# A selective scan on five engines: inflow products in pairs, and the skip term summed on TensorE

## The chip, the cores and the metric

One Trainium2 chip, eight cores, one program on all of them with no traffic between them. Cores 0 to 3 work on the first image of the batch and cores 4 to 7 on the second. The time is device time in microseconds (us) of the slowest core. All data is float32.

## The reference

Two layers on x of shape (2, 512, 64, 64), each on a group-normalized input and added back. Layer 0 is a Mamba layer: tokens L = 4096, inner width 1024, 16 states.

```python
xs = silu(causal_conv(in_proj_x(xn)) + conv_b)
dt, Bm, Cm = split(xs @ x_proj_w.T)
delta = softplus(dt @ dt_proj_w.T + dt_proj_b)
def step(h, inp):                    # over the tokens, for each of 16 states n
    u_t, d_t, b_t, c_t = inp
    dA = exp(d_t[..., None] * A)
    dBu = (d_t * u_t)[..., None] * b_t[:, None, :]
    h = dA * h + dBu
    y = einsum('bdn,bn->bd', h, c_t)
y = (scan(step) + xs * D_skip) * silu(z)
out = y @ out_proj_w.T
```

Layer 1 is linear attention with 8 heads (softmax of the keys over the tokens). The change leaves it alone.

## The kernel before, in words

Every core computes the whole of layer 0 for its image and a quarter of layer 1's output channels. Layer 0 walks over 8 chunks of 512 tokens. A chunk has 8 channel tiles (j) of 128 channels, and a tile has 16 states (n): 1024 steps in all, each working on 128 x 512 elements. In a step of state n:

- ScalarE computes the decay exp(delta * A) (L563), two steps ahead.
- The inflow du * B, with du = delta * xs, comes from one of three engines. VectorE multiplies du (a copy in PSUM, `du_ps`) with a row of B spread over the partitions (`b_rows`), L812, one step ahead. GpSimd does the same from SBUF (L861), one state per instruction, at the slots in `POOL_INFLOW`. TensorE multiplies the turned du with a diagonal of B (L923), or turns back a du that ScalarE has scaled (L577, L921).
- VectorE runs the recurrence as one scan (L828) with a start value from `carry`. One operand of each scan is in PSUM (one of three banks, `x_ps`) and the other in SBUF.
- h lies in a ring of 12 states, `hs` (`H_RING`). After every second step GpSimd multiplies two states with two rows of C in one instruction of 1024 elements per partition (L877).
- TensorE sums the products over the states into `y_ps` by transposing them through the identity (L1089), five steps later: at step 9 the first five at once, then one in each step. A place of the ring is free again when its state is summed (`n_summed`) and its last column has been copied to `carry` by ScalarE (L549).

When a tile's 16 sums are done, ScalarE copies `y_ps` out (`Y_COPY`, slot 6 of the next tile, L689), TensorE turns it back into a bank of `x_ps` (L892, slot 7), VectorE adds xs * D (L763, `Y_SKIP`, slot 9, in front of scan 9) and GpSimd multiplies by the gate silu(z) (L869, `Y_GATE`). The bank is needed again for the decay of state 11, so ScalarE's exp for 11 waits for L763.

All order is written out by hand. Each engine runs the same loop over chunks, tiles and slots (slot n of a tile is step n), and constants say in which slot other work comes: du (L846, slot 3, GpSimd), softplus (slot 1, ScalarE, with a table load before it and one after it, L670 and L563), the z projection (L1000), the next chunk's norm, input projection (L958), convolution (L733, three operations of VectorE, L739), the output projection of the chunk before (L1053). An engine works strictly in the order of its queue. Within a slot GpSimd first issues its inflow, then the product with C, which waits for scan n.

At the end of a chunk SP stores the next chunk's B and C rows and loads them back spread over 128 partitions, each row when its last user is done.

Of the kernel before, what the change touches and what calls it, by code (L numbers as in the profile page):

```python
# [7 lines left out]
ALU = mybir.AluOpType  # L8
# [20 lines left out]

BY_VECTOR = (2, 7, 12, 14)  # L30
BY_POOL = (3, 5, 8, 11, 15)
BY_TENSOR = (0, 1, 4, 6, 9, 10, 13)
BY_SCALAR = (10, 13)
BY_DIAG = tuple(n for n in BY_TENSOR if n not in BY_SCALAR)
# [3 lines left out]

POOL_INFLOW = {15: 3, 1: 5, 5: 8, 7: 11, 11: 15}
SCALE_LEAD, SCALED_RING = 3, 2  # L40
# [47 lines left out]
DT_MM, SOFTPLUS = 14, 1  # L88
DU, DU_TURN, DU_T, DU_COPY = 3, DU_AFTER - 1, DU_AFTER, 14
Z_MM, Z_TANH, Z_SILU = (5, 6, 6, 8), 10, 13  # L90
Y_COPY, Y_BACK, Y_SKIP, Y_GATE = 6, Y_AFTER - 1, 9, 9

# [70 lines left out]
def mamba_and_linear_attention(nc, x, ln_w, ln_b, in_proj, conv_w, conv_b, x_proj, dt_proj, dt_b, a_log, d_skip,  # L163
# [10 lines left out]
    with outer:  # L174
# [12 lines left out]
        with layer0:  # L187
# [32 lines left out]
            carry = sb("carry", [P, STEPS], layer0)  # L220
            y_turned = sb("y_turned", [P, T], layer0)
            delta = sb("delta", [P, 2, T], layer0)
            du = sb("du", [P, 2, T], layer0)
# [29 lines left out]
            def state(step):  # L253

                return hs[:, step % H_RING, 1:]

            def weighted(step):
# [156 lines left out]
            n_summed = sem("n_summed")  # L414
            y_skip = sem("y_skip")
            gated = sem("gated")
# [39 lines left out]
            with ExitStack() as main:  # L456
# [81 lines left out]
                def scalar_chunk(act, c, scan, front, project):  # L538
                    f = c + 1
                    for j in range(JT):  # L540
                        for n in range(STATE):
# [154 lines left out]
                def vector_chunk(dve, c, scan, front, project):  # L696
                    f = c + 1
                    for j in range(JT):
                        for n in range(STATE):
# [59 lines left out]
                            if n == Y_SKIP and ((scan and j > 0) or (project and j == 0)):  # L759
# [5 lines left out]
                                if not scan:  # L765
                                    dve.wait_ge(y_skip, tile)
                                    dve.wait_ge(zs_ready, tile)
                                    dve.tensor_tensor(xs[:, o % 2, jp, :], xs[:, o % 2, jp, :], zs[:, :],
                                                      ALU.mult).then_inc(gated, 1)

# [30 lines left out]

                            if scan and n + 1 in BY_VECTOR:
                                nn = n + 1
                                v = BY_VECTOR.index(nn)
                                if v == 0:
                                    dve.wait_ge(du_copied, tile + 1)
                                row = BROADCAST.index(nn)
                                if j == 0:
                                    dve.wait_ge(b_loaded[row], 16 * (c + 1))
                                wait(dve, n_summed, step + 2 - H_RING)  # L810
                                wait(dve, carried, carries_done(1 - H_RING))
                                dve.tensor_tensor(state(step + 1), du_ps[:, :], b_rows[:, row, :],  # L812
                                                  ALU.mult).then_inc(dbu_ready, 1)

# [17 lines left out]
                def gpsimd_chunk(pool, c, scan, front, project):  # L832
                    for j in range(JT):
                        for n in range(STATE):
# [13 lines left out]

                            if n in POOL_INFLOW:
                                m = POOL_INFLOW[n]  # L850
                                at = step - n + (m if m > n else STATE + m)
                                to, cb = at // STATE, at // STEPS
                                if scan if m > n or j < JT - 1 else front:
                                    number = N_P * to + BY_POOL.index(m)
                                    row = BROADCAST.index(m)
                                    pool.wait_ge(du_ready, to + 1)
                                    if to % JT == 0:
                                        pool.wait_ge(b_loaded[row], 16 * (cb + 1))
                                    wait(pool, n_summed, at + 1 - H_RING)
                                    wait(pool, carried, (at - H_RING) // CARRIES + 1)  # L860
                                    pool.tensor_tensor(state(at), du[:, to % 2, :], b_rows[:, row, :],  # L861
                                                       ALU.mult).then_inc(dbu_pool, 1)

                            if n == Y_GATE and scan and (j > 0 or project):
                                jp, o = (j - 1) % JT, (c if j > 0 else c - 1)
                                pool.wait_ge(y_skip, tile)
                                pool.wait_ge(zs_ready, tile)
                                settle(pool, pool_fence)
                                pool.tensor_tensor(xs[:, o % 2, jp, :], xs[:, o % 2, jp, :], zs[:, :],  # L869
                                                   ALU.mult).then_inc(gated, 1)  # L870
                            if scan and n % 2 == 1:
# [8 lines left out]
                def tensor_chunk(pe, c, scan, front, project):  # L880
                    f = c + 1
                    for j in range(JT):
                        for n in range(STATE):
# [197 lines left out]
                            for ns in (*SUMS.get(n, ()), *SUMS.get(n + STATE, ())):  # L1081
# [615 lines left out]
```

## Time and profile before

| | |
|---|---|
| time, median of 3 runs (lowest, highest) | 2209.87 us (2205.64, 2244.26) |
| the profiled execution: time; span of its slowest core | 2203.18 us; 2201.5 us (core 3) |
| spans of the eight cores; their granted TensorE clock | 2177.6 to 2201.5 us; 0.977 to 0.982 |
| busy: PE, DVE, POOL, ACT | 89%, 85%, 81%, 70% |
| layer 0's loop of 1024 scans | from 113 to about 1932 us |
| the last projection and the add, then layer 1 | to 1958 us, to 2201.5 us |

PE is TensorE, PEld its weight loads, DVE VectorE, ACT ScalarE, POOL GpSimd, SP SyncE. Busy time is the time in which at least one instruction of the engine was under way. Matmuls are pipelined, so PE's busy time counts the tail of each isolated group too.

### The profile page before, as it was taken

The numbers are of one execution on the slowest core, as the hardware profiler recorded it, in microseconds if no ns is written. First come the engines' busy times: TensorE is split into PE (matmuls) and PEld (weight loads), VectorE is DVE, ScalarE is ACT, GpSimd is POOL, SyncE is SP. The second block draws the span as 40 slices with busy tenths as digits, with TensorE's granted clock in tenths as the row PEclk, the third lists the DMA queues.
The fourth block names the chain that finished last, engine by engine and source line by source line (L and its number), as shares of the span: only waits on it lengthen the run. The fifth ranks groups of instructions, "written<-read, shape, count | busy, mean of one in ns | idle before, by whom it ended". The sixth has DMA issues, their size and how long they took to land. (4 is left out here: it accounts for less than half of the span.)

```text
span 2201.5 us, 32436 instructions; the slowest of 8 cores (2177.6 to 2201.5 us)
## 1 busy us (share of the span) xinstructions
PE 1957.4 (89%) x10710; PEld 1396.5 (63%) x10710; DVE 1872.8 (85%) x2040; ACT 1544.9 (70%) x2897; POOL 1780.4 (81%) x1057
## 2 busy tenths in 40 slices
PE   2778898999899989999899999999999899879999
PEld 1356665666666666666566666666666666658787
DVE  4589998999899989999899999999999999942464
ACT  1478777777777778778777777788777777633462
POOL 1079898888989898889898999899888999944472
PEclk9889999999999999999999999999999999989999
DMA  9040025100610061004300241015100710060001
GB/s 289 12 110 1 1 53 141 34 15 2 173 53 15 2 173 39 29 1 105 108 29 1 49 145 40 9 22 172 34 15 2 226 39 15 7 209 1 1 1 39
DMA packets 88868, 132.95 MB, mean 60 GB/s; under 512 B 24092, under 2 KB 46236, under 8 KB 88316
## 3 DMA queue, kind: packets, MB, share of 16 engines
q1 hardware_dynamic: 85532, 124.58, 19.9%
q10 hardware_dynamic: 3168, 6.29, 1.0%
q8 instruction: 86, 1.41, 0.3%
q14 instruction: 82, 0.67, 0.1%
HBM read 118.46 MB, written 12.39 MB: 59 GB/s over the span
## 5 line engine op out<-in xcount | busy, mean ns | idle before, releaser
L877 POOL TENSOR_TENSOR hs<-hs,c_rows 128x1024 f32<-128x1024 f32 x512 | 1117.8, 2185 | 128.4 <-DVE hs L828 109.6
L828 DVE TENSOR_TENSOR_SCAN hs<-bank,carry,hs 128x512 f32<-128x512 f32 x576 | 711.1, 1264 | 27.0 <-POOL hs L861 14.2
L1089 PEld LDWEIGHTS bank<-identity,hs 128*128 128x128 f32 x4096 | 483.2, 142 | 229.2 <-issue 208.9
L828 DVE TENSOR_TENSOR_SCAN hs<-da,carry,bank 128x512 f32<-128x512 f32 x448 | 564.7, 1270 | 53.2 <-ACT da L563 24.8
L1089 PE MATMUL bank<-identity,hs 128*128 128x128 f32 x4096 | 551.9, 274 | 9.2 <-POOL hs L877 9.2
L563 ACT ACTIVATE bank<-delta,neg_a 128x512 f32<-128x512 f32 x576 | 392.8, 686 | 217.5 <-DVE hs L828 153.9
L861 POOL TENSOR_TENSOR hs<-du,b_rows 128x512 f32<-128x512 f32 x320 | 408.7, 1277 | 34.1 <-issue 14.7
L923 PE MATMUL bank<-b_diag,du_t 128*128 128x128 f32 x2560 | 354.4, 282 | 61.0 <-DVE hs L828 59.8
L563 ACT ACTIVATE da<-delta,neg_a 128x512 f32<-128x512 f32 x448 | 320.8, 716 | 79.5 <-DVE hs L828 78.5
L923 PEld LDWEIGHTS bank<-b_diag,du_t 128*128 128x128 f32 x2560 | 317.6, 195 | 83.8 <-issue 44.2
L958 PE MATMUL bank<-xn,w_in_x 128*128 128x512 f32 x512 | 265.2, 610 | 33.6 <-DVE xs L739 25.0
L1000 PE MATMUL bank<-xn,w_in_z 128*128 128x512 f32 x512 | 254.3, 608 | 0.0
L812 DVE TENSOR_TENSOR hs<-bank,b_rows 128x512 f32<-128x512 f32 x256 | 173.1, 676 | 2.4 <-PE bank L1089 1.4
L1053 PE MATMUL bank<-xs,w_out 128*128 128x512 f32 x350 | 174.5, 593 | 0.4 <-DVE xres L791 0.4
L577 ACT ACTIVATE du_scaled<-du_t,b_turned 128x128 f32<-128x128 f32 x512 | 162.8, 390 | 0.0
L733 DVE SCALAR_TENSOR_TENSOR bank<-raw,w_conv,bank 128x512 f32<-128x512 f32 x180 | 134.7, 749 | 15.6 <-ACT bank L642 11.1
L1000 PEld LDWEIGHTS bank<-xn,w_in_z 128*128 128x128 f32 x512 | 92.8, 196 | 82.3 <-issue 82.3
L958 PEld LDWEIGHTS bank<-xn,w_in_x 128*128 128x128 f32 x512 | 84.5, 195 | 72.0 <-issue 33.4
L921 PE MATMUL bank<-identity,du_scaled 128*128 128x128 f32 x512 | 79.3, 278 | 48.9 <-DVE hs L828 40.4
L846 POOL TENSOR_TENSOR du<-delta,xs 128x512 f32<-128x512 f32 x64 | 81.4, 1272 | 47.9 <-ACT delta L670 47.9
L921 PEld LDWEIGHTS bank<-identity,du_scaled 128*128 128x128 f32 x512 | 58.0, 141 | 81.1 <-issue 69.3
L1552 PE MATMUL l_bank<-x_parts 128*128 128x512 f32 x384 | 98.0, 405 | 1.7 <-ACT x_parts L1373 1.7
(216 smaller groups left out, 2342.5 us busy)
## 6 DMA issues: line engine op xcount, KB each, us to landing
c_rows<-b_and_c_rows SPq DMA_DIRECT2D x64, 512.0 KB, 12.4
b_rows<-b_and_c_rows SPq DMA_DIRECT2D x72, 256.0 KB, 11.9
w_out<-in_out_proj SPq DMA_DIRECT2D x30, 512.0 KB, 3.8
b_diag<-b_diagonals SPq DMA_DIRECT2D x35, 256.0 KB, 7.2
x<-x SPq DMA_DIRECT2D x8, 1024.0 KB, 12.7
xres<-in_x SPq DMA_DIRECT2D x28, 256.0 KB, 7.8
x<-xres SPq DMA_DIRECT2D x28, 256.0 KB, 2.4
xn<-in_x ACTq DMA_DIRECT2D x6, 1024.0 KB, 18.5
```

What stands on the lines that cost most here:

```text
L563: act.activation(da[:, nn % X_RING, :] if nn in BY_TENSOR else x_ps[ring_bank(nn)][:, :], delta[:, jn % 2, :], ACT.Exp, scale=neg_a[:, jn, ...
L577: last = act.activation(du_scaled[:, number % SCALED_RING, q * P:(q + 1) * P], du_t[:, jn % 2, q * P:(q + 1) * P], ACT.Copy, scale=b_turne ...
L812: dve.tensor_tensor(state(step + 1), du_ps[:, :], b_rows[:, row, :], ALU.mult).then_inc(dbu_ready, 1)
L828: dve.tensor_tensor_scan(state(step), decay, inflow, carry[:, STATE * j + n:STATE * j + n + 1], ALU.mult, ALU.add).then_inc(h_ready, 1)
L861: pool.tensor_tensor(state(at), du[:, to % 2, :], b_rows[:, row, :], ALU.mult).then_inc(dbu_pool, 1)
L877: pool.tensor_tensor(hs[:, two, 0:T], hs[:, two, 1:], c_rows[:, n - 1:n + 1, :], ALU.mult).then_inc(hc_ready, 2)
L921: mm = pe.transpose(inflow, du_scaled[:, place, q * P:(q + 1) * P], identity[:, :])
L923: mm = pe.matmul(inflow, du_t[:, jn % 2, q * P:(q + 1) * P], b_diag[:, BY_DIAG.index(nn), q, :], start=True, stop=True)
L958: mm = pe.matmul(in_ps(f, t)[:, :], w_in_x[:, ct, t * P:(t + 1) * P], xn[:, f % 2, ct, :], start=ct == 0, stop=ct == CT - 1)
L1000: mm = pe.matmul(pb[:, :], w_in_z[:, ct, j * P:(j + 1) * P], xn[:, c % 2, ct, :], start=ct == 0, stop=ct == CT - 1)
L1053: mm = pe.matmul(pout[:, :], out_weights(o, ct)[:, k, :], xs[:, o % 2, k, :], start=k == 0, stop=k == JT - 1)
L1089: mm = pe.matmul(y_ps[:, q * P:(q + 1) * P], weighted(STATE * (JT * c + js) + ns)[:, q * P:(q + 1) * P], identity[:, :], start=ns == 0 and ...
```

## The change

The 16 states are dealt out anew. VectorE had 2, 7, 12 and 14 and has 10 and 11. GpSimd had 3, 5, 8, 11 and 15 and has 2, 3, 5, 6, 7, 14 and 15. TensorE had 0, 1, 4, 6, 9, 10 and 13 and has 0, 1, 4, 8, 9, 12 and 13, of which ScalarE scales 9 and 13 (before: 10 and 13). Neighbouring states of VectorE and GpSimd are computed by one instruction of 1024 elements per partition, whose du operand is repeated with a step of zero: (10,11) on VectorE in slot 7; (6,7) in slot 3, (14,15) in slot 11 and the next tile's (2,3) in slot 13 on GpSimd. State 5 stays single, in slot 1. du moves from slot 3 to slot 5.

The skip term is computed by ScalarE (a copy with the scale D, slot 7) and added into `y_ps` by four more transposes on TensorE (slot 13). VectorE then multiplies the turned-back sum in PSUM by the gate in one operation; its add and GpSimd's gate operation are gone.

```diff
-BY_VECTOR = (2, 7, 12, 14)
-BY_POOL = (3, 5, 8, 11, 15)
-BY_TENSOR = (0, 1, 4, 6, 9, 10, 13)
-BY_SCALAR = (10, 13)
+BY_VECTOR = (10, 11)
+BY_POOL = (2, 3, 5, 6, 7, 14, 15)
+BY_TENSOR = (0, 1, 4, 8, 9, 12, 13)
+BY_SCALAR = (9, 13)
...
-POOL_INFLOW = {15: 3, 1: 5, 5: 8, 7: 11, 11: 15}
+POOL_INFLOW = {1: (5,), 3: (6, 7), 11: (14, 15), 13: (2, 3)}
+VECTOR_INFLOW = {7: (10, 11)}
...
-DU, DU_TURN, DU_T, DU_COPY = 3, DU_AFTER - 1, DU_AFTER, 14
+DU, DU_TURN, DU_T, DU_COPY = 5, DU_AFTER - 1, DU_AFTER, 14
...
-Y_COPY, Y_BACK, Y_SKIP, Y_GATE = 6, Y_AFTER - 1, 9, 9
+Y_COPY, SKIP_COPY, Y_BACK, Y_GATE, SKIP_SUM = 6, 7, Y_AFTER - 1, 9, 13
...
-                                    wait(act, y_skip, tile)
+                                    wait(act, gated, tile)
...
+                            if scan and n == SKIP_COPY:
+                                act.wait_ge(xs_ready, tile + 1)
+                                wait(act, n_summed, STATE * tile)
+                                act.activation(skipped[:, :], xs[:, c % 2, j, :], ACT.Copy,
+                                               scale=skip[:, j:j + 1]).then_inc(skipped_ready, 1)
...
-                                dve.scalar_tensor_tensor(xs[:, o % 2, jp, :], xs[:, o % 2, jp, :], skip[:, jp:jp + 1],
-                                                         x_ps[Y_BANK][:, :], ALU.mult, ALU.add).then_inc(y_skip, 1)
...
+                                dve.wait_ge(zs_ready, tile)
+                                dve.tensor_tensor(xs[:, o % 2, jp, :], x_ps[Y_BANK][:, :], zs[:, :],
+                                                  ALU.mult).then_inc(gated, 1)
...
+                            if scan and n in VECTOR_INFLOW:
+                                ms = VECTOR_INFLOW[n]
...
+                                wait(dve, n_summed, step - n + ms[-1] + 1 - H_RING)
+                                wait(dve, carried, carries_done(ms[-1] - n - H_RING))
+                                dve.tensor_tensor(states(step - n + ms[0], len(ms)),
+                                                  du_ps[:, :].unsqueeze(1).broadcast_to([P, len(ms), T]),
+                                                  b_rows[:, row:row + len(ms), :], ALU.mult).then_inc(dbu_ready, len(ms))
...
+                                    wait(pool, n_summed, at + len(ms) - H_RING)
+                                    wait(pool, carried, (at + len(ms) - 1 - H_RING) // CARRIES + 1)
+                                    pool.tensor_tensor(states(at, len(ms)),
+                                                       du[:, to % 2, :].unsqueeze(1).broadcast_to([P, len(ms), T]),
+                                                       b_rows[:, row:row + len(ms), :], ALU.mult
+                                                       ).then_inc(dbu_pool, len(ms))
...
-                            if n == Y_GATE and scan and (j > 0 or project):
...
+                            if scan and n == SKIP_SUM:
+                                pe.wait_ge(skipped_ready, tile + 1)
+                                for q in range(BLOCKS):
+                                    pe.matmul(y_ps[:, q * P:(q + 1) * P], skipped[:, q * P:(q + 1) * P], identity[:, :],
+                                              start=False, stop=False, is_transpose=True, skip_group_check=True)
```

## Rows read from the trace of the kernel before

**Rows 1.** Busy time of the engines in layer 0's loop, stretch by stretch view

```profile
core 3: us, PE busy (x) PEld busy (x) DVE busy (x) ACT busy (x) POOL busy (x), PEclk, DMA share, GB/s
113.00:1932.00 1819.00, 1652.38 (x9407) 1167.02 (x9406) 1695.26 (x1731) 1398.72 (x2649) 1646.21 (x956) 0.98 0.21 57
```

**Rows 2.** The same view, one inner chunk cut at each L763 (a tile each)

```profile
1002.09:1026.55 24.46, 20.93 (x137) 16.12 (x136) 23.46 (x25) 20.55 (x40) 24.46 (x15) 1.00 0.30 54
1026.55:1055.25 28.70, 22.95 (x139) 16.78 (x138) 23.05 (x23) 20.24 (x38) 28.66 (x18) 0.94 0.93 272
1055.25:1089.10 33.85, 31.80 (x169) 21.12 (x167) 30.74 (x29) 25.64 (x45) 27.20 (x16) 1.00 0.14 45
1089.10:1116.86 27.76, 25.24 (x143) 17.72 (x144) 24.00 (x26) 21.46 (x39) 24.71 (x15) 1.00 0.11 39
1116.86:1145.89 29.03, 29.03 (x159) 19.69 (x158) 28.09 (x30) 20.69 (x41) 25.79 (x16) 1.00 0.10 33
1145.89:1174.31 28.42, 26.14 (x154) 18.51 (x153) 28.07 (x30) 22.27 (x46) 24.84 (x15) 1.00 0.08 23
1174.31:1207.27 32.96, 29.18 (x155) 19.89 (x154) 30.84 (x36) 25.72 (x52) 27.00 (x17) 0.95 0.00 1
1207.27:1235.57 28.30, 27.84 (x155) 19.01 (x153) 28.07 (x32) 22.17 (x44) 24.24 (x15) 1.00 0.00 1
sum 233.48, PE 213.11 PEld 148.83 DVE 216.32 ACT 178.74 POOL 206.91; mean PE 26.64 PEld 18.60 DVE 27.04 ACT 22.34 POOL 25.86
```

**Rows 3.** The same view, the last chunk's eight tiles: their sum

```profile
sum 204.90, PE 185.75 PEld 136.63 DVE 188.49 ACT 147.74 POOL 204.62; mean PE 23.22 PEld 17.08 DVE 23.56 ACT 18.47 POOL 25.58
```

**Rows 4.** Groups by line: count, busy us, mean ns, idle before, releasers

```profile
L877 POOL TENSOR_TENSOR hs<-hs,c_rows 128x1024 f32<-128x1024 f32 x512 | 1117.8, 2185 | 128.4 <-DVE hs L828 109.6 <-PE bank L1089 16.4
...
L828 DVE TENSOR_TENSOR_SCAN hs<-da,carry,bank 128x512 f32<-128x512 f32 x448 | 564.7, 1270 | 53.2 <-ACT da L563 24.8 <-issue 10.9 <-ACT bank L563 9.6
...
L861 POOL TENSOR_TENSOR hs<-du,b_rows 128x512 f32<-128x512 f32 x320 | 408.7, 1277 | 34.1 <-issue 14.7 <-DMA b_rows<-b_and_c_rows 9.8 <-PE bank L1089 8.0
...
L563 ACT ACTIVATE da<-delta,neg_a 128x512 f32<-128x512 f32 x448 | 320.8, 716 | 79.5 <-DVE hs L828 78.5
...
L812 DVE TENSOR_TENSOR hs<-bank,b_rows 128x512 f32<-128x512 f32 x256 | 173.1, 676 | 2.4 <-PE bank L1089 1.4 <-issue 0.4
...
L869 POOL TENSOR_TENSOR xs<-xs,zs 128x512 f32<-128x512 f32 x63 | 80.5, 1278 | 14.1 <-DVE xs L763 14.1
...
L763 DVE SCALAR_TENSOR_TENSOR xs<-xs,skip,bank 128x512 f32<-128x512 f32 x64 | 46.9, 733 | 35.6 <-PE bank L892 35.6
...
L680 ACT ACTIVATE bank<-du 128x512 f32<-128x512 f32 x64 | 37.4, 584 | 0.0
...
L705 DVE TENSOR_TENSOR xn<-xn,bank 128x2048 f32<-128x2048 f32 x7 | 16.0, 2288 | 6.8 <-PE bank L933 6.8
```

**Rows 5.** Order of time on DVE: start us, duration us, instruction

```profile
1033.58 0.68 DVE L812 TENSOR_TENSOR hs<-bank,b_rows 128x512 f32<-128x512 f32 x1
1034.18 1.27 DVE L828 TENSOR_TENSOR_SCAN hs<-da,carry,bank 128x512 f32<-128x512 f32 x1
```

**Rows 6.** Order of time on POOL

```profile
1013.85 1.28 POOL L861 TENSOR_TENSOR hs<-du,b_rows 128x512 f32<-128x512 f32 x1
1015.09 2.17 POOL L877 TENSOR_TENSOR hs<-hs,c_rows 128x1024 f32<-128x1024 f32 x1
1017.22 1.27 POOL L861 TENSOR_TENSOR hs<-du,b_rows 128x512 f32<-128x512 f32 x1
```

**Rows 7.** Order of time on PE, without a gap

```profile
1123.18 0.60 PE L1089 MATMUL bank<-identity,hs 128*128 128x128 f32 x4
1123.62 0.60 PE L921 MATMUL bank<-identity,du_scaled 128*128 128x128 f32 x4
```

**Rows 8.** Waits in the whole run: us in total, times, longest

```profile
PE bank L923 <- DVE hs L828: 59.8, 86, 1.5
...
POOL hs L877 <- PE bank L1089: 16.4, 8, 2.7
```

More of the change, by code:

```diff
@@ L221, in mamba_and_linear_attention @@
             y_turned = sb("y_turned", [P, T], layer0)
+            skipped = sb("skipped", [P, T], layer0)
             delta = sb("delta", [P, 2, T], layer0)
@@ L255, in state, with states @@
                 return hs[:, step % H_RING, 1:]
+            def states(step, count):
+                return hs[:, step % H_RING:step % H_RING + count, 1:]
             def weighted(step):
@@ L414, in mamba_and_linear_attention @@
             n_summed = sem("n_summed")
-            y_skip = sem("y_skip")
+            skipped_ready = sem("skipped_ready")
             gated = sem("gated")
@@ L758, in vector_chunk @@
                                                          ALU.mult).then_inc(zs_ready, 1)
-                            if n == Y_SKIP and ((scan and j > 0) or (project and j == 0)):
+                            if n == Y_GATE and ((scan and j > 0) or (project and j == 0)):
                                 jp, o = (j - 1) % JT, (c if j > 0 else c - 1)
                                 dve.wait_ge(y_back, tile)
-                                dve.scalar_tensor_tensor(xs[:, o % 2, jp, :], xs[:, o % 2, jp, :], skip[:, jp:jp + 1],
-                                                         x_ps[Y_BANK][:, :], ALU.mult, ALU.add).then_inc(y_skip, 1)
[L765 to L769, printed above, removed]
+                                dve.wait_ge(zs_ready, tile)
+                                dve.tensor_tensor(xs[:, o % 2, jp, :], x_ps[Y_BANK][:, :], zs[:, :],
+                                                  ALU.mult).then_inc(gated, 1)
                             for number, (ct, _, add_slot) in enumerate(LAST_HALF if scan and not front else ()):
@@ L799, in carries_done @@
                                 return STEPS // CARRIES * c + (slot + back) // CARRIES + 1
[L802 to L805, printed above, removed]
+                            if scan and n in VECTOR_INFLOW:
+                                ms = VECTOR_INFLOW[n]
+                                if ms[0] == BY_VECTOR[0]:
                                     dve.wait_ge(du_copied, tile + 1)
[L807 to L813, printed above, removed]
+                                row = BROADCAST.index(ms[0])
+                                for r in range(row, row + len(ms)) if j == 0 else ():
+                                    dve.wait_ge(b_loaded[r], 16 * (c + 1))
+                                wait(dve, n_summed, step - n + ms[-1] + 1 - H_RING)
[3 more added lines that the diff above has]
+                                                  b_rows[:, row:row + len(ms), :], ALU.mult).then_inc(dbu_ready, len(ms))
                             if scan:
@@ L849, in gpsimd_chunk @@
                             if n in POOL_INFLOW:
-                                m = POOL_INFLOW[n]
+                                ms = POOL_INFLOW[n]
+                                m = ms[0]
                                 at = step - n + (m if m > n else STATE + m)
@@ L853, in gpsimd_chunk @@
                                 if scan if m > n or j < JT - 1 else front:
-                                    number = N_P * to + BY_POOL.index(m)
                                     row = BROADCAST.index(m)
                                     pool.wait_ge(du_ready, to + 1)
[L857 to L862, printed above, removed]
-                            if n == Y_GATE and scan and (j > 0 or project):
[L865 to L870, printed above, removed]
+                                    for r in range(row, row + len(ms)) if to % JT == 0 else ():
+                                        pool.wait_ge(b_loaded[r], 16 * (cb + 1))
+                                    wait(pool, n_summed, at + len(ms) - H_RING)
[4 more added lines that the diff above has]
+                                                       ).then_inc(dbu_pool, len(ms))
                             if scan and n % 2 == 1:
```

## The prediction

> **What bounds the kernel now.** The order of reading: first the busy times over layer 0's loop, then one inner chunk cut into its eight tiles, then the costs of single instructions. Over the loop no engine is full, and three are close together: VectorE 1695 of 1819 us, TensorE 1652, GpSimd 1646; ScalarE has 1399 [rows 1]. A mean doesn't say which one sets the pace, because the load changes from tile to tile. In the chunk cut by tiles [rows 2] the reader should look in each line for the engine whose busy time is nearly the length:
> - Tiles 1 and 2 (24.46 and 28.70 us): GpSimd has no idle time. VectorE idles for 5.6 us in the second.
> - Tile 3 (33.85): TensorE 31.8, VectorE 30.7. Tile 4 (27.76): nobody is full, TensorE leads.
> - Tile 5 (29.03): TensorE is full, VectorE 28.1.
> - Tiles 6, 7, 8 (28.42, 32.96, 28.30): VectorE 28.1, 30.8, 28.1. In 8 TensorE has 27.8 too, in 6 and 7 the next engine is 2 to 4 us lower.
>
> The last chunk has no convolution, and there GpSimd is busy for 204.62 of 204.90 us [rows 3]. So VectorE sets some three tiles in eight, GpSimd two (and all of the last chunk), TensorE one alone and several partly. What VectorE is spared counts in its own tiles only, and there only down to the next engine.
>
> **VectorE.** Instructions overlap a little, so I price them from start to start. An inflow of one state takes 0.60 us [rows 5]. A pair isn't in the trace. Between the product of 512 elements (676 ns) and the one of 2048 with a repeated PSUM operand (2288 ns) [rows 4] a straight line gives 1213 ns for 1024 elements, less the 0.08 of overlap 1.13 us; ends are 1.07 (the slope alone, without any fixed part) and 1.20 (two singles). The skip operation L763 goes (0.73 - 0.08 = 0.65), the gate comes: the same kind as L812, 0.60. Per tile 4 x 0.60 + 0.65 - 1.13 - 0.60 = 1.32 us less, 84 us over 64 tiles.
>
> Not all of it is free time won. State 4 waits in many tiles for ScalarE, which has two table loads around its softplus in slot 1 (24.8 us in the scans' row, [rows 4]). The inflow of state 2, which ran in slot 1, lay under this; where that wait exists, 0.6 of the 1.32 turns into more waiting.
>
> **GpSimd.** From start to start an inflow takes 1.24 us and a product with C 2.13 [rows 6]; gate and du are of the inflow's size [rows 4]. Before: 8 x 2.13 + 7 x 1.24 = 25.7 us per tile, which agrees with the 25.6 of the last chunk [rows 3]. After: 11 x 2.13 + 2 x 1.24 = 25.9, if a pair costs what a product of 1024 elements costs. The repeated du isn't in the trace for this engine. Bounds: 2.13 and 2 x 1.24 = 2.48. I take 2.13, since VectorE's line above holds one repeated operand at no visible extra. So +0.2 us per tile (12 in all), at worst +1.2 (79 in all). du moves two slots back and lies behind one product more; its next user, the turn on TensorE, comes in slot 10. That is three products later, some 6 us, so I cost it at nothing. If that cover were gone, the inflows of states 0 and 1 would wait for du_t.
>
> On this engine the Trainium skill speaks against the change: "GPSIMD Engine Reference", section "When to use GPSIMD", puts elementwise work on VectorE and calls GpSimd about twice as slow with two inputs. The trace agrees (1277 against 676 ns [rows 4], 1.9 times). What follows from it as a mechanism is the second rival.
>
> **TensorE.** Four transposes from start to start take 0.44 us [rows 7]: +28 us over 64 tiles, on an engine that is full in tile 5 and has 27.8 of 28.3 in tile 8. Their input is ready six slots earlier, so no wait. The other inflows keep their number (seven, five by diagonals).
>
> **ScalarE.** The skip copy is from SBUF to SBUF with a scale, as the exp into `da`: 0.72 us; the cheaper end is 0.58, L680 into PSUM [rows 4]. 46 us in all, on the engine with the most room (22.3 of 29 us in a mean tile, [rows 2]). It comes in slot 7, one slot ahead of nothing that VectorE is short of. du_scaled now shares slot 6 with the copy of y; the turn-back has three scans of 1.27 us to hide under [rows 4], 3.8 us against the 2.6 of exp, scaling and copy (my estimate from lines of that size: 0.7, four quarters of 0.3, 0.6). The exp of state 11 waits for the gate where it waited for the skip operation, at the same place.
>
> **Waits and queues.** Pairs need two free places in the ring at once. (14,15) in slot 11 needs state 3 summed, as 15 did. (2,3) needs the sum of state 7, as 3 did, but two slots sooner: TensorE makes this sum in slot 12 and GpSimd asks for it after its product for 8 and 9, its pair, and the one for 10 and 11. Behind the asking instruction queue the products for 12 to 15, and behind those the sums. (6,7) and (10,11) need states of the tile before, long summed. SP's loads keep their number and bytes, but row 2 of a new chunk is wanted two slots sooner than row 3 was; GpSimd's inflows have waited 9.8 us in the whole run for such a load [rows 4], so I cost that at nothing, and at 10 us if it comes at each chunk.
>
> **The sum.** For an inner chunk, tile by tile: 1 and 2 +0.2 each (GpSimd). 3 -0.5 and 4 -0.8: TensorE leads, but it waits for scans there too (59.8 us over the run for one of its lines [rows 8]), and this part moves up with VectorE. 5 +0.4 (TensorE). 6 -1.2, nearly all. 7 -0.9 (a wait behind the table loads stays). 8 -0.6, then TensorE is full. Together -3.2, times 7 chunks -22. The last chunk: 8 x 0.2 = +1.5. The end has one operation less in its chain: -0.65. Sum -21. The profiled execution took 2203.2 us, 6.7 under the median of the runs; it would take 2182, the median 2189.
>
> **Rivals.**
> 1. VectorE's relief counts nearly everywhere, since what looks like a full TensorE or GpSimd is only lag that the ring absorbs. For: VectorE has the most busy time; GpSimd waits 109.6 us for scans [rows 4], and TensorE's busy time counts tails. Against: the full lines of rows 2 and 3. Price: -60 to -84; with -75, 2135.
> 2. GpSimd is the bound and the pair saves nothing (2.48 each, or the slower engine tells): tiles 1 and 2 +1.2 each, the last chunk +10, the others as forecast: 7 x (-3.2 - 0.4 + 2.4) + 10 - 1 = +1, so 2211.
> 3. Slower: the early wait of pair (2,3) for TensorE's sum. GpSimd's products now wait for TensorE 8 times in the run, 2.0 us each [rows 8]. If TensorE's slot 12 is later than GpSimd's third instruction after scan 9, each such tile loses 2.0 us and VectorE then waits for states 2, 6 or 14. It decides in the tiles where TensorE has over 27 us of work, four of eight: 7 x 4 x 2.0 = 57, and the gain is gone: 2267. Against: 8 times in 64 tiles is seldom.
> 4. The repeated operand makes an instruction split or the pair isn't kept in one: then the relief on VectorE is 1.2 us and GpSimd has the end of 2.48, as in rival 2.
>
> **Chances.** Forecast, with its own range 2155 to 2210: 0.60. Rival 1: 0.16. Rivals 2 and 4: 0.14. Rival 3: 0.10. Two per cent (44 us) is about what a measurement of this kernel tells from no change. Faster by more than that means under 2166: rival 1 and the fast edge of the forecast, 0.20. Slower means over 2254: most of rival 3, 0.08. The rest is 0.72. The range goes from rival 1's near side to beyond rival 2: 2135 to 2235.
>
> **What would show it.** The profile after should have VectorE's busy time in the loop lower by about 84 us, TensorE's higher by some 28, GpSimd's by 12 (group of 1024 elements, 2185 ns; if 2500, rival 2), ScalarE's by 46 (one copy of 0.72). The pair on VectorE should show 1213 ns. Light tiles and the last chunk should keep their length (205 to 207 us), and tiles 6 and 7 lose about 1 us each. A new line of GpSimd waiting in its pairs for TensorE's sums speaks for rival 3. The prediction fails if the tiles that I gave to TensorE and GpSimd shorten with VectorE's work.

## The result, and the profile after

The changed kernel takes 2220.3 us (median of 9 runs) against 2211.5 for the kernel before: ratio 1.0069, 95% interval 1.0046 to 1.0092. I had forecast 2189, faster. The time lies inside the stated range (2135 to 2235), but it moved the other way. The ratio leaves out executions in which the cores of a die ran at a lower clock; the two medians hold them, so their quotient is another. All ratios below are to the kernel before, run alongside; the groups of experiments ran on different chips.

All but one of the ratios in this document lie within 2% of 1. What carries the argument is mostly the lengths of the tiles, which repeat closely: tile 1 took 24.45 to 24.47 us in all 48 cases (eight cores, six chunks) before, and 26.50 to 26.57 after.

The first view is again the busy time per stretch, of layer 0's loop and of one inner chunk cut at each gate (L775); the lines stand in the order of [rows 1] and [rows 2] (columns as there).

```profile
113.00:1950.00 1837.00, 1671.24 (x9658) 1192.82 (x9658) 1617.26 (x1537) 1434.38 (x2712) 1697.34 (x829) 0.98 0.21 56
1005.54:1032.07 26.53, 23.50 (x146) 18.49 (x145) 22.22 (x22) 19.92 (x39) 26.53 (x14) 0.94 0.31 62
1032.07:1062.07 30.00, 23.55 (x139) 17.76 (x138) 21.74 (x20) 21.82 (x40) 28.69 (x15) 0.89 0.92 256
1062.07:1095.90 33.83, 33.30 (x180) 22.56 (x179) 29.34 (x26) 25.49 (x45) 27.39 (x14) 1.00 0.12 39
1095.90:1122.46 26.56, 24.51 (x142) 17.25 (x141) 22.80 (x23) 22.73 (x41) 24.56 (x13) 1.00 0.14 41
1122.46:1152.88 30.42, 30.42 (x167) 20.78 (x166) 26.87 (x27) 20.89 (x40) 28.70 (x14) 1.00 0.09 29
1152.88:1180.05 27.17, 24.86 (x151) 17.99 (x150) 26.86 (x28) 23.10 (x46) 23.82 (x12) 1.00 0.09 28
1180.05:1211.53 31.48, 28.06 (x157) 19.08 (x157) 29.84 (x32) 25.45 (x51) 28.29 (x15) 1.00 0.00 1
1211.53:1239.94 28.41, 28.01 (x159) 19.42 (x158) 27.07 (x28) 24.01 (x47) 25.04 (x13) 1.00 0.00 1
```

In the loop VectorE's busy time fell from 1695 to 1617 us and GpSimd's rose from 1646 to 1697: GpSimd is now the most loaded engine. Tiles 6 and 7 are shorter (28.42 to 27.17, 32.96 to 31.48), tile 8 is not (28.30 to 28.41). Tiles 4 and 5 moved against each other (27.76 to 26.56, 29.03 to 30.42); TensorE is without a gap in tile 5 as before, so this is one stretch of TensorE cut at another place, 56.8 us before and 57.0 after. The surprise is tile 1: 24.46 to 26.53. On the two slowest cores, which are shown here, six inner chunks together take what they took (averaged over all eight cores they grew by 9 us), and the last one is longer:

```profile
335.94:1728.52 1392.58, 1283.17 (x7369) 909.10 (x7368) 1239.57 (x1189) 1099.53 (x2082) 1278.07 (x625) 0.99 0.22 58
1728.52:1941.79 213.27, 188.00 (x1160) 138.70 (x1159) 178.91 (x163) 152.66 (x285) 212.35 (x105) 0.99 0.23 65
```

Before, the same two stretches are

```profile
324.78:1716.98 1392.20, 1275.88 (x7178) 892.58 (x7177) 1297.28 (x1333) 1072.27 (x2035) 1241.41 (x721) 0.99 0.21 58
1716.98:1921.88 204.90, 185.75 (x1135) 136.63 (x1133) 188.49 (x187) 147.74 (x278) 204.62 (x120) 0.99 0.23 68
```

So the 17.0 us between the two spans (2201.5 and 2218.5) are: +11.2 until the first chunk's end (335.94 - 324.78), +0.4 in six chunks, +8.4 in the last, -2.9 behind it.

In the six chunks each tile, summed, moved by: tile 1 +12.5 us, tile 2 +1.4, tile 3 -0.9, tile 4 -7.2, tile 5 +8.3, tile 6 -7.5, tile 7 -6.9, tile 8 +0.7.

The costs of single instructions, groups by line and shape (columns as in [rows 4]):

```profile
L868 POOL TENSOR_TENSOR hs<-du,b_rows 128x1024 f32<-128x1024 f32 x192 | 455.4, 2372 | 61.3 <-PE bank L1091 30.6 <-DVE hs L835 23.9 <-DMA b_rows<-b_and_c_rows 6.6
L879 POOL TENSOR_TENSOR hs<-hs,c_rows 128x1024 f32<-128x1024 f32 x512 | 1113.1, 2188 | 80.6 <-DVE hs L835 79.1
L818 DVE TENSOR_TENSOR hs<-bank,b_rows 128x1024 f32<-128x1024 f32 x64 | 77.3, 1208 | 23.5 <-DMA b_rows<-b_and_c_rows 13.0 <-PE bank L1091 10.6
L775 DVE TENSOR_TENSOR xs<-bank,zs 128x512 f32<-128x512 f32 x64 | 42.9, 670 | 13.3 <-PE bank L894 13.3
L699 ACT ACTIVATE skipped<-xs,skip 128x512 f32<-128x512 f32 x64 | 45.5, 711 | 0.2
```

GpSimd's pair costs 2372 ns, not 2185. The other prices are the forecast ones. The waits of VectorE's scans in the whole run (us, times, longest), after and then before:

```profile
DVE hs L835 <- POOL hs L868: 72.2, 31, 3.2
DVE hs L835 <- ACT da L569: 69.3, 83, 1.7
```

```profile
DVE hs L828 <- ACT da L563: 26.4, 36, 1.7
DVE hs L828 <- POOL hs L861: 14.2, 16, 2.5
```

Both grew, by 58 and 43 us. The work taken from VectorE (77 us of busy time in the whole run) came back as waiting. One light tile in order of time shows where (start, duration, in brackets the idle time and its releaser): VectorE, then GpSimd.

```profile
1256.50 1.28 DVE L835 TENSOR_TENSOR_SCAN hs<-da,carry,bank 128x512 f32<-128x512 f32 x1 [1.27 <-ACT da L569]
1257.70 1.26 DVE L835 TENSOR_TENSOR_SCAN hs<-bank,carry,hs 128x512 f32<-128x512 f32 x1
1261.79 1.28 DVE L835 TENSOR_TENSOR_SCAN hs<-bank,carry,hs 128x512 f32<-128x512 f32 x1 [2.84 <-POOL hs L868]
```

```profile
1257.16 2.22 POOL L879 TENSOR_TENSOR hs<-hs,c_rows 128x1024 f32<-128x1024 f32 x1
1259.30 2.39 POOL L868 TENSOR_TENSOR hs<-du,b_rows 128x1024 f32<-128x1024 f32 x1
```

Scan 4 waits 1.27 us for ScalarE (the table loads), scan 6 waits 2.84 us for the pair (6,7), which GpSimd starts only after its product for states 0 and 1.

### The profile page after: what moved, and what is told of

It reads as the page before. It is cut to its first block and busy times, and to the rows that moved or that the text cites. A ratio compares the mean times of both kernels' runs of the same rounds, so it can differ in the third digit from the quotient of the medians.

```text
span 2218.5 us, 32750 instructions; the slowest of 8 cores (2201.9 to 2218.5 us)
## 1 busy us (share of the span) xinstructions
PE 1977.2 (89%) x10966; PEld 1423.1 (64%) x10966; DVE 1795.9 (81%) x1847; ACT 1581.3 (71%) x2961; POOL 1831.3 (83%) x930
## 5 line engine op out<-in xcount | busy, mean ns | idle before, releaser
L835 DVE TENSOR_TENSOR_SCAN hs<-da,carry,bank 128x512 f32<-128x512 f32 x448 | 568.3, 1271 | 97.8 <-ACT da L569 69.3
L868 POOL TENSOR_TENSOR hs<-du,b_rows 128x1024 f32<-128x1024 f32 (+1 forms) x256 | 537.3, 2099 | 62.9 <-PE bank L1091 30.6
L1091 PE MATMUL bank<-identity,hs 128*128 128x128 f32 x4096 | 549.0, 274 | 28.8 <-POOL hs L879 27.8
L960 PE MATMUL bank<-xn,w_in_x 128*128 128x512 f32 x512 | 258.4, 604 | 27.2 <-DVE xs L750 18.6
L818 DVE TENSOR_TENSOR hs<-bank,b_rows 128x1024 f32<-128x1024 f32 x64 | 77.3, 1208 | 23.5 <-DMA b_rows<-b_and_c_rows 13.0
## 6 DMA issues: line engine op xcount, KB each, us to landing
c_rows<-b_and_c_rows SPq DMA_DIRECT2D x64, 512.0 KB, 12.5
```

The source lines that it names most:

```text
L835: dve.tensor_tensor_scan(state(step), decay, inflow, carry[:, STATE * j + n:STATE * j + n + 1], ALU.mult, ALU.add).then_inc(h_ready, 1)
L868: pool.tensor_tensor(states(at, len(ms)), du[:, to % 2, :].unsqueeze(1).broadcast_to([P, len(ms), T]), b_rows[:, row:row + len(ms), :], AL ...
L960: mm = pe.matmul(in_ps(f, t)[:, :], w_in_x[:, ct, t * P:(t + 1) * P], xn[:, f % 2, ct, :], start=ct == 0, stop=ct == CT - 1)
```

## The experiments

Five theories: A, GpSimd's work per tile sets the light tiles and the last chunk; B, the additions on TensorE and ScalarE made it slow; C, the two free places of the ring that a pair asks for; and later D, how far VectorE may run ahead of GpSimd, which the slot of each inflow sets; E, work of VectorE ahead of scan 4 that lay under the table loads. Light tile is tile 1. Where lines of an edit are left out below, "..." stands for them.

**The two halves.**

```diff
 skip_only, against the changed kernel: the old deal, the new skip and gate
-BY_VECTOR = (10, 11)
+BY_VECTOR = (2, 7, 12, 14)
...
-POOL_INFLOW = {1: (5,), 3: (6, 7), 11: (14, 15), 13: (2, 3)}
+POOL_INFLOW = {15: (3,), 1: (5,), 5: (8,), 7: (11,), 11: (15,)}
...
-DU, DU_TURN, DU_T, DU_COPY = 5, DU_AFTER - 1, DU_AFTER, 14
+DU, DU_TURN, DU_T, DU_COPY = 3, DU_AFTER - 1, DU_AFTER, 14
 deal_only: the kernel before, with the change's deal, slots and pairs
```

> The kernel before with only the second half of the change: the skip term by ScalarE and TensorE, the gate by VectorE out of PSUM. Theory A (GpSimd's work per tile sets the light tiles): GpSimd falls from 25.7 to 24.5 us per tile, the last chunk from 205 to about 197 us and two light tiles in each other chunk by about 1 us each, TensorE's 0.44 us shows only in its own tile: ratio to before 0.985 to 0.992. Theory B (the additions on TensorE and ScalarE are what made the change slow): 1.003 to 1.010, with the heavy tiles 0.4 us or more longer and the light ones as before.

> The kernel before with only the new deal of the states and the pairs; skip and gate stay as before, so GpSimd has the gate too. Theory A: GpSimd has 8 x 2.14 + 3 x 2.33 + 3 x 1.24 = 27.8 us per tile; the last chunk takes 222 us and most tiles of the others are no shorter than 27.8: ratio 1.02 to 1.03. Theory B: about 1.000, since the additions on TensorE and ScalarE are gone. Theory C (the order of the waits, two free places of the ring at once, is what costs): 1.007 to 1.012, with waits of GpSimd's inflows for TensorE's sums as in the changed kernel.

skip_only: 0.9946 (0.991 to 0.9982). deal_only: 1.0151 (1.0113 to 1.019). The halves have opposite signs, and B falls: with the additions and the old deal the kernel is faster. The rows of skip_only, tiles 6, 7, 8 and 1, and its last chunk:

```profile
1143.43:1171.84 28.41, 26.56 (x158) 18.95 (x157) 28.01 (x30) 22.81 (x46) 23.36 (x14) 1.00 0.08 23
1171.84:1203.31 31.47, 27.90 (x159) 19.25 (x158) 30.89 (x35) 26.07 (x54) 25.80 (x16) 1.00 0.00 1
1203.31:1231.55 28.24, 28.16 (x159) 19.44 (x157) 28.00 (x31) 22.72 (x45) 23.05 (x14) 1.00 0.01 1
1231.55:1255.94 24.39, 21.36 (x141) 16.55 (x140) 23.45 (x24) 21.09 (x42) 23.50 (x14) 1.00 0.30 55
1709.52:1908.59 199.07, 186.85 (x1167) 139.23 (x1165) 187.95 (x186) 151.00 (x284) 195.30 (x112) 1.00 0.22 70
```

The last chunk falls by 5.8 us, since GpSimd has 1.24 us less per tile and is no longer full. The ratio is less good than A's 0.985 to 0.992, and this shows where A was wrong: the light tile was to fall by about 1 us and stays at 24.39, with GpSimd now busy for 23.5 of it. So in the kernel before it was VectorE that set this tile, though GpSimd had no idle time in it. In deal_only, where GpSimd has the gate as well, the light tile (27.7) and the last chunk are GpSimd's alone:

```profile
1738.69:1960.66 221.97, 190.23 (x1128) 139.09 (x1127) 179.93 (x163) 149.51 (x277) 221.97 (x113) 0.97 0.23 62
```

222 us is what A forecast from 27.8 us per tile. The ratio is under A's 1.02 and over C's 1.012, since the other tiles did not all grow to 27.8: tiles 4 and 6 took 26.6 and 27.2.

**TensorE's and ScalarE's share.** In no_skip_term the slot-7 copy and the slot-13 transposes are deleted.

> The changed kernel without ScalarE's skip copy and TensorE's four transposes for it; the skip term is left out of the output. Theory A: TensorE's own stretches (the third to the fifth tile after the norm) shorten by 0.4 us a tile, 1 to 1.5 us per chunk, and nothing in the light ones: ratio 1.001 to 1.005, the last chunk 213 us still. Theory B (the additions on TensorE and ScalarE made the change slow): 0.99 to 0.997, the last chunk shorter too.

1.0038 (1.001 to 1.0067). The light tile stays at 26.5; tile 5 falls from 30.4 to 30.0, TensorE's 0.44 us; tile 8 keeps its 28.4. As theory A has it.

**The price of the pair.**

```diff
 after_singles
+                                    for i in range(len(ms)):
+                                        pool.tensor_tensor(state(at + i), du[:, to % 2, :], b_rows[:, row + i, :],
...
 pair_plain_operand (plain: 1024 elements per partition of w_in_z)
...
-                                                       du[:, to % 2, :].unsqueeze(1).broadcast_to([P, len(ms), T]),
+                                                       plain if len(ms) > 1 else du[:, to % 2:to % 2 + 1, :],
```

> The changed kernel with each pair of GpSimd issued as two single products in the same slot, behind the same waits. Theory A: 2 x 1.24 = 2.48 us in place of 2.33, 0.45 us per tile more where GpSimd is full: last chunk 213 to 217 us, ratio to before about 1.010 to 1.012 (the changed kernel has 1.007). If a pair were as cheap as I forecast (2.13) this would be 1.02 or more. Theory C: no change, 1.005 to 1.008, since VectorE gets the first state of a pair 1.2 us sooner.

> The changed kernel with GpSimd's pairs reading 1024 plain elements of an unused weight in place of du repeated; the output is wrong by that. If the repeated operand makes the pair dear (2372 ns against 2185 for the product with C): 2185 ns, GpSimd 26.0 us per tile, last chunk 209 us, ratio 1.001 to 1.004. If the price comes from something else, such as the place in the ring that is written: 2370 ns and 1.007.

after_singles: 1.0051 (1.0024 to 1.0077), last chunk 215.5 us, light tile 26.1 or 26.5. The last chunk is as A forecast, the ratio is not: it is below my 1.010, and its interval overlaps the changed kernel's. Pairing on GpSimd bought nothing that the runs can tell. As the singles stand behind the same waits, this run doesn't test whether those waits cost anything. pair_plain_operand: 1.0039 (1.0005 to 1.0073), which can't tell 1.001 to 1.004 from 1.007, but the group is as dear as with du repeated:

```profile
L872 POOL TENSOR_TENSOR hs<-w_in_z,b_rows 128x1024 f32<-128x1024 f32 x192 | 454.7, 2368 | 64.8 <-DVE hs L836 37.8 <-PE bank L1095 11.0 <-issue 10.5
```

So the repeated operand is free, and my suspicion fell. The price is in a row of the kernel before that I had not looked for, a subtraction of 2048 elements in layer 1 (its output has another type):

```profile
L1292 POOL TENSOR_TENSOR x_parts<-x,x_parts 128x2048 fp32r<-128x2048 f32 x8 | 36.7, 4592 | 50.2 <-ACT x_parts L1287 50.2
```

The straight line from 1277 ns (512 elements) to it gives 2382 for 1024, and the inflow of 1536 elements in triple (3462 ns, below) lies 1090 above the pair as the pair lies 1095 above the single. The product with C, 2185, is the one that lies off the line.

**The balance between GpSimd and VectorE.**

```diff
 five_on_vector
...
-POOL_INFLOW = {1: (5,), 3: (6, 7), 11: (14, 15), 13: (2, 3)}
+POOL_INFLOW = {3: (6, 7), 11: (14, 15), 13: (2, 3)}
-VECTOR_INFLOW = {7: (10, 11)}
+VECTOR_INFLOW = {4: (5,), 7: (10, 11)}
 six_seven_on_vector
...
-POOL_INFLOW = {1: (5,), 3: (6, 7), 11: (14, 15), 13: (2, 3)}
+POOL_INFLOW = {1: (5,), 11: (14, 15), 13: (2, 3)}
-VECTOR_INFLOW = {7: (10, 11)}
+VECTOR_INFLOW = {5: (6, 7), 7: (10, 11)}
```

> The changed kernel with state 5's inflow moved from GpSimd to VectorE (slot 4). Theory A: GpSimd 25.3 us per tile in place of 26.55, VectorE 0.6 more: last chunk about 203 us, light tiles 1.2 us shorter, ratio 0.990 to 0.998. Theory B or C: the waits stay, ratio 1.003 to 1.010.

> The changed kernel with the pair (6,7) on VectorE in slot 5: GpSimd 24.2 us per tile in place of 26.5, VectorE 0.2 us less than before. Theories A and D alike: light tile 24.3, last chunk 197 to 200, the three VectorE tiles as before or 0.2 shorter: ratio 0.992 to 0.998. If two free places for a pair cost VectorE waits on TensorE's sums: above 1.0.

five_on_vector: 1.0005 (0.9972 to 1.0038), light tile 24.5, last chunk 203.5. The last chunk came out as A forecast; the light tile fell by 2.0 us, more than the 1.2 that load gives; the ratio is over A's 0.998, since tiles 6 and 7 grew to 28.7 and 31.9. six_seven_on_vector: 1.0104 (1.0079 to 1.0129), against 0.992 to 0.998 by A and D. The last chunk fell to 202 and the light tile to 24.7, but tiles 6, 7 and 8 became 29.3, 33.0 and 29.4, longer than with either deal. Relieving GpSimd further than its light tiles need costs VectorE's tiles. In tile 8 the excess over the kernel before can be read: VectorE is busy for 28.08 us, as before (28.07), and the 1.2 us of waits that the changed kernel has in this tile are there too (0.7 for the exp, 0.5 for which no releaser is shown), where the kernel before has none. Over the run the waits for the exp were 64.8 us, 38 more than before. In tile 6 a wait of 1.0 us for the turn-back comes on top. Why the turn-back is late there is open.

**The order on GpSimd.**

```diff
 triple
-POOL_INFLOW = {1: (5,), 3: (6, 7), 11: (14, 15), 13: (2, 3)}
+POOL_INFLOW = {1: (5, 6, 7), 11: (14, 15), 13: (2, 3)}
 early_pair
-POOL_INFLOW = {1: (5,), 3: (6, 7), 11: (14, 15), 13: (2, 3)}
+POOL_INFLOW = {1: ((5,), (6, 7)), 11: ((14, 15),), 13: ((2, 3),)}
...
 du_back
-DU, DU_TURN, DU_T, DU_COPY = 5, DU_AFTER - 1, DU_AFTER, 14
+DU, DU_TURN, DU_T, DU_COPY = 3, DU_AFTER - 1, DU_AFTER, 14
```

> The changed kernel with states 5, 6 and 7 in one product of GpSimd in slot 1, in place of 5 in slot 1 and (6,7) in slot 3. Theory A (GpSimd's load alone): one instruction fewer, its tile 26.55 to 26.2 us, the last chunk 213 to about 210.5, the light tile of each other chunk 26.5 to 26.2: ratio to before 1.004 to 1.006. Theory D (what counts is how far VectorE may run ahead of GpSimd, which the late slot of (6,7) shortens): the light tile falls further, to 25.5 or less, since VectorE has its inflows for 6 and 7 one product sooner: ratio 0.999 to 1.003.

> The changed kernel with GpSimd's pair (6,7) issued in slot 1, right behind state 5, and not in slot 3: one product with C earlier, the same work. Theory A (load alone): nothing, the light tile 26.5, the last chunk 213 us, ratio to before 1.005 to 1.009. Theory D (how far VectorE may run ahead): the wait of scan 6 in the light tile, 2.8 us, falls by up to 2.1 us and the tile to 25.5 or less, the last chunk as it was: 1.001 to 1.006. If the places of the ring aren't free so early, GpSimd waits for TensorE's sums and it is slower.

> The changed kernel with du in slot 3 as before. I costed its move at nothing: tile lengths within 0.3 us of the changed kernel's, ratio to before 1.004 to 1.010. If the move is what makes the first tile or the light ones long, these shorten by 1 us or more and the ratio is below 1.003.

du_back: 1.0204 (1.0176 to 1.0231), the strongest effect of all and against my expectation. In slot 3 du stands in front of the pair (6,7) and delays it by 1.24 us; the work is the same. Scans wait 119.7 us for GpSimd, and tiles 6, 7, 8 and 1 and the last chunk are

```profile
1164.24:1192.62 28.38, 25.33 (x152) 18.03 (x151) 26.85 (x29) 23.23 (x46) 25.03 (x13) 1.00 0.08 26
1192.62:1223.82 31.20, 27.76 (x157) 19.02 (x156) 29.85 (x33) 25.45 (x51) 27.10 (x14) 1.00 0.00 1
1223.82:1253.45 29.63, 28.01 (x159) 19.39 (x158) 27.07 (x29) 24.60 (x48) 26.26 (x14) 1.00 0.01 3
1253.45:1280.39 26.94, 22.28 (x146) 17.31 (x145) 22.21 (x21) 19.63 (x37) 26.58 (x14) 0.99 0.31 65
1750.72:1972.53 221.81, 195.50 (x1161) 143.90 (x1160) 178.58 (x164) 152.89 (x285) 211.60 (x104) 0.95 0.20 61
```

GpSimd idles now even in the last chunk (211.6 of 221.8), which load alone can't explain. early_pair goes the other way by one product: scans wait 25 us for GpSimd in place of 72, and on core 3 the light tile (of a middle chunk) and the last chunk are

```profile
989.98:1014.54 24.56, 21.37 (x145) 16.88 (x144) 22.22 (x22) 19.99 (x39) 24.56 (x13) 1.00 0.20 39
1698.84:1911.01 212.17, 188.78 (x1164) 139.91 (x1162) 179.46 (x163) 152.70 (x285) 212.17 (x105) 0.99 0.24 69
```

GpSimd has no idle time in the last chunk, as before the edit. The light tiles of the six inner chunks were 24.5 (four of them) and 26.1; over all eight cores the mean is 25.4, against 26.5 in the changed kernel and at equal work. This is theory D. The ratio is 1.0057 (1.0027 to 1.0088), hardly below the change's. In the profile the slowest core (core 1) had a granted clock of 0.82 from the first gate to 350 us; it was 19 us behind core 3 at that chunk's end and 32 at the end of the run. So a part of what the order won isn't seen in the time of the slowest core: taken over all cores of the runs that the ratio uses, the median span is 2198.7 us against 2189.6 before, 1.004 (the changed kernel's, on another chip, is 2210.6). triple: light tile 25.6 on the slowest core and 26.0 in the mean of all, between D's 25.5 and A's 26.2; last chunk 210.7, as A said; the ratio, 1.0108 (1.0049 to 1.0167), is above what either forecast, and too wide to settle anything.

**The start.**

> The changed kernel, and in front of the first chunk SP issues the nine rows of B ahead of the rows of C (later chunks as they are). The first gate comes at 169.3 us in the changed kernel and at 161.4 before. If the start is late because pairs need two rows and VectorE's pair comes in slot 7: 3 to 8 us sooner, ratio 1.003 to 1.005. If rows of C then come late, nothing is won: 1.007.

1.0094 (1.0061 to 1.0128), first gate at 169.2 us: nothing won, the rows of C came late instead (GpSimd's products wait 8.4 us for them). Why the first gate comes 8 us later is open. The 8 us are of the two slowest cores: over the cores it comes at 157.7 to 161.4 us before and at 160.2 to 169.3 after, 5 us later in the mean.

**The work ahead of scan 4, and two better versions.**

```diff
 two_on_vector
...
-POOL_INFLOW = {1: (5,), 3: (6, 7), 11: (14, 15), 13: (2, 3)}
-VECTOR_INFLOW = {7: (10, 11)}
+POOL_INFLOW = {1: (5,), 3: (6, 7), 11: (14, 15), 13: (3,)}
+VECTOR_INFLOW = {1: (2,), 7: (10, 11)}
 two_on_vector_early_pair
+POOL_INFLOW = {1: ((5,), (6, 7)), 11: ((14, 15),), 13: ((3,),)}
...
```

> The changed kernel with state 2's inflow on VectorE in slot 1 (under the table loads of the softplus) and 3 alone on GpSimd. Both engines have the same work as in five_on_vector (1.0005: tiles six to eight 28.8, 31.9, 28.3), only the slot differs. Theory E (what VectorE is spared in slot 1 turns into waiting for ScalarE at state 4): VectorE's 0.6 us are free there, tiles six to eight 27.1 to 27.4, 31.5, 28.3, as in the changed kernel, waits of scans for the exp into da 30 to 45 us in place of 69; GpSimd 25.4 us, last chunk 203: ratio 0.993 to 0.998. If the cover doesn't matter: as five_on_vector, 1.000.

> The same with the pair (6,7) in slot 1 behind state 5. If theories D and E both hold, the light tile is 24.5 and the last chunk at GpSimd's 25.4 us a tile, the other tiles as in two_on_vector: ratio 0.991 to 0.997, not above two_on_vector by more than the noise.

two_on_vector: 0.995 (0.991 to 0.9989). Tiles 6, 7, 8 are 27.4, 31.6 and 28.3 with 0.6 us more on VectorE, against 27.2, 31.5 and 28.4 in the changed kernel: state 2 costs VectorE 0.2 us or less there. The waits for the exp fell from 69 to 49 us, less than I said, and in five_on_vector they had fallen to 41. So either inflow ahead of scan 4 lies under the table loads, and E holds; but what made tile 6 of five_on_vector long is another thing, a wait of 1.28 us for the turn-back (L894) that two_on_vector doesn't have. two_on_vector_early_pair: 0.9921 (0.9886 to 0.9956), light tile 23.6, waits for GpSimd 18.7 us. In the tiles D and E add up (light tile 24.8 in two_on_vector); the intervals of the two ratios overlap too far to show it in the time.

The last kernel keeps the old deal with the new skip and gives the slot of GpSimd's old gate to one inflow:

```diff
 twelve_on_gpsimd, against skip_only (VectorE's product of state 12 goes too)
-BY_VECTOR = (2, 7, 12, 14)
-BY_POOL = (3, 5, 8, 11, 15)
+BY_VECTOR = (2, 7, 14)
+BY_POOL = (3, 5, 8, 11, 12, 15)
-POOL_INFLOW = {15: (3,), 1: (5,), 5: (8,), 7: (11,), 11: (15,)}
+POOL_INFLOW = {15: (3,), 1: (5,), 5: (8,), 7: (11,), 9: (12,), 11: (15,)}
```

> The kernel before with the new skip and gate (as in skip_only, 0.9946) and the inflow of state 12 moved from VectorE into GpSimd's free slot 9, so GpSimd has its old 25.7 us per tile and VectorE 0.6 us less. The three VectorE tiles 0.6 us shorter each than in skip_only (28.4, 31.5, 28.2), the light tile 24.4 to 24.7 if VectorE may run ahead, the last chunk 199 to 205: ratio 0.990 to 0.997. If the balance is wrong, 1.000 and more.

0.9886 (0.9852 to 0.992), the lowest ratio; its interval overlaps that of two_on_vector_early_pair, which ran on another chip. Tiles 6, 7, 8 and 1, and the last chunk:

```profile
1129.45:1157.27 27.82, 26.57 (x158) 18.96 (x157) 27.42 (x30) 22.73 (x46) 24.44 (x15) 1.00 0.07 23
1157.27:1188.13 30.86, 27.74 (x159) 19.26 (x158) 30.28 (x34) 25.97 (x54) 26.95 (x17) 1.00 0.00 1
1188.13:1215.77 27.64, 27.64 (x159) 19.39 (x157) 27.40 (x30) 22.64 (x45) 24.19 (x15) 1.00 0.00 1
1215.77:1240.23 24.46, 21.83 (x145) 17.01 (x144) 22.89 (x23) 21.56 (x42) 24.46 (x15) 1.00 0.32 62
1693.79:1899.54 205.75, 190.12 (x1163) 140.72 (x1161) 183.33 (x179) 150.72 (x284) 205.53 (x121) 0.98 0.22 68
```

Each of VectorE's tiles is 0.6 us below skip_only's, the light tile stays at 24.5 though GpSimd has its old 25.7 us, and the last chunk is back at 205.8: the tiles are as forecast, the last chunk and the ratio just outside (199 to 205, 0.990 to 0.997).

## Why the prediction was wrong

- **VectorE.** Right in its prices (pair 1208 ns for 1213, gate 670), though the row of 2048 elements (L705) is a subtraction and not a product. 77 us of busy time went, for 84. Tiles 6 and 7 lost 1.2 and 1.5 us for 1.2 and 0.9 (TensorE stood 1.9 and 1.7 us under VectorE there, not "2 to 4"); tile 8 gave 0 for 0.6. The three together lost 2.6 for 2.7, with luck: 7 gave what 8 withheld. The -0.6 of tile 8 also left out TensorE's own +0.44, which with 27.84 us already fills 28.30. But that isn't what held the tile: without the addition (no_skip_term) it takes 28.4 still. VectorE's 1.0 us less of busy time (28.07 to 27.07) became 1.2 us of waits, 0.7 of them for the exp.
- **The table loads.** That the inflow of state 2 lay under them was named, and the wait grew as said (26.4 to 69.3 us). I charged almost nothing of it to a tile; in tile 8 it ate most of the gain. What it would have cost to leave state 2 where it was, 0.2 us or less (two_on_vector), is what the move could win.
- **GpSimd's pair: the mis-sized term.** I took the product with C (2185 ns) as the nearest row and kept 2.48 us from start to start for the upper end. From start to start it is 2.33 (2.32 in the tile above, 1259.30 to 1261.62), so +0.8 us per tile in place of +0.2: 3 x 2.33 + 2 x 1.24 against 7 x 1.24, with the products with C unchanged. In the last chunk, where GpSimd is full, this gives 8 x 0.8 = 6.3 of the measured +8.4 against my +1.5; GpSimd's busy time in the loop rose by 51 us for my 12.
- **Tile 1, the failed step.** "1 and 2 +0.2 each" took a GpSimd without idle time for the engine that sets the tile, and priced its added work alone. The tile was 24.46 before, under GpSimd's own 25.7: VectorE set it (skip_only: 24.39 with GpSimd no longer full), ran ahead and let GpSimd fall behind. Work on GpSimd ahead of an inflow decides how far that goes, and the change put the pair (6,7) behind the product for (0,1), three slots ahead of its scan. The tile grew by 2.1 us, to GpSimd's full 26.5. du_back (26.9, slower) and early_pair (24.5 in part of the chunks) showed it by moving one instruction at equal work. In the six inner chunks this is +12.5 us for my +1.2, the largest part of the miss.
- **Tiles 3, 4 and 5, and 2.** I gave TensorE's tiles -0.5, -0.8 and +0.4, since TensorE's waits would move up with VectorE. They took -0.9 + 1.1 (4 and 5 together) = +0.2 us in six chunks, for my -5.4. Tile 2 came out near (+1.4 for +1.2), but by another cause than GpSimd's load, as the point on the start tells.
- **Moving du at no cost.** I looked at who waits for du, and not at who stands behind it in the queue. In the new deal its place is worth 1.3%, and slot 5 is the better one (du_back).
- **Rival 2** (GpSimd the bound) was nearest, with 2211 for 2220; its price for the pair was too high and its reach too small. Rival 3 named a wait that exists (30.6 us of pairs for TensorE's sums). In the profile it isn't passed on: its long cases in the chunk shown lie in tiles 3 (1.6 us) and 8 (0.9 and 1.7), and no scan of these tiles waits for GpSimd; the scans of the inner chunks wait for it in tiles 1, 2 and 4. No run takes that wait away by itself. Rival 1's price didn't come, but its reason, that a full GpSimd can be lag that the ring absorbs, was right for tile 1. Rival 4 didn't come.
- **The start**, +11 us up to the end of the first chunk, was in no term. 2.0 of it is the light tile at that chunk's end. I had costed late rows of B at nothing, or at 10 us if they come late in each chunk. In the first tile GpSimd's inflows wait 8.2 us for rows, VectorE's pair 3.7; before, GpSimd's waited 9.8 [rows 4], so there only the 3.7 are new. The rest isn't explained. VectorE's pair waits for rows once more in four of the later chunks, in tile 2, which grows with it:

```profile
DVE hs L818 <- DMA b_rows<-b_and_c_rows: 13.0, 5, 3.7
```

These 13.0 - 3.7 = 9.3 us come on the slow cores: cores 1, 3, 5 and 6 (spans 2213 to 2219 us) have 5.6 to 9.3 us of it, the other four (2202 to 2211 us) 0.7 at most. Tile 2 took 26.5 us where the pair didn't wait and 28.1 to 30.0 where it did. Before, tile 2 was as long on the slowest core (25.7 to 30.2 us), so the sum of the six chunks there doesn't show it. How many microseconds of the whole time these waits cost, no run tells.

Of the 38 us between forecast and profile (-21 and +17), up to rounding: 20 in the six inner chunks (-19 and +0.4), of which tile 1 has 11; 14 up to the end of the first chunk, for which I had -3; 7 in the last; and 2 the other way at the end.

## What to carry to other kernels

Price an instruction of a new size on a line through two sizes of its own kind, not by one row of the same size with other operands. An engine without idle time in a stretch need not set its length: compare the length with the engine's own work per tile. When an engine feeds another in a fixed order, ask of every instruction that is added or moved what stands behind it in the queue and how far ahead of its use that then is: here one instruction of 1.24 us in the wrong slot cost more than the whole change. A relief is worth the time of the tiles that the engine sets; the best version moved work so that VectorE's tiles fell while GpSimd kept its old load, and did without the pairs.

## What the runs showed of the hardware

- GpSimd's two-input product costs 1277 ns at 512 elements, 2372 at 1024 and 3462 at 1536 (in triple), a subtraction of 2048 elements 4592: 2.13 to 2.21 ns for each further element, with one operand repeated or not (2372 and 2368). The product with C, from and to the same ring rows, takes 2185 for 1024. The cause of that difference wasn't found.
- VectorE's product of 1024 elements with a repeated PSUM operand takes 1208 ns, one of 512 676 [rows 4], and a subtraction of 2048 elements with such an operand 2288 [rows 4].
- "GPSIMD Engine Reference" of the Trainium skill gives, in section "Performance versus the Vector engine", 4497 ns for a two-input add of 2048 elements on GpSimd and 2293 on VectorE. The trace agrees within about 2% (4592 and 2288, both for subtractions). The ratio of nearly two alone doesn't decide where work belongs: deal_only, which moves more to GpSimd, is slower (1.0151), and twelve_on_gpsimd, which moves one state to it in a free slot, is faster than skip_only in its VectorE tiles.
